# Two sets of load buffers at the end, and wider node matmuls, in a two-layer graph network kernel

**Profiler page.** The page is one execution under the profiler, slowest core; times in us unless marked ns, Lnnn a source line. Parts: engine busy times, 40 slices in busy tenths (PEclk is TensorE's granted clock), DMA queues, the critical chain, the costliest instruction groups (busy, mean ns, idle before and its releaser), DMA issues.

```text
span 3572.1 us, 69285 instructions
## 1 busy us (share of the span) xinstructions
PE 2766.7 (77%) x11356; PEld 1631.3 (46%) x11356; DVE 2316.0 (65%) x4992; ACT 2042.4 (57%) x6516; POOL 2241.2 (63%) x1670
## 2 busy tenths in 40 slices
PE   2678888888888888978888788877877878878342
PEld 1444444444444446844444444444444444444142
DVE  5078888888888885336666666666666666666334
ACT  2544444444444442247777777777777777877222
POOL 0067777777777771017777777777777777777500
PEclk9999999999999996569999999999999999999755
DMA  4544444444444442039999999999999999999954
GB/s 103 175 111 112 111 110 111 111 111 112 110 111 112 112 109 22 10 80 178 178 179 176 184 180 182 180 180 179 179 180 181 181 182 178 185 180 180 164 127 98
DMA packets 470977, 504.09 MB, mean 141 GB/s; under 512 B 122196, under 2 KB 451297, under 8 KB 470809
## 3 DMA queue, kind: packets, MB, share of 16 engines
q0 software_dynamic: 159744, 272.74, 46.0%
q1 hardware_dynamic: 278444, 176.24, 20.8%
q10 hardware_dynamic: 32746, 54.66, 5.0%
HBM read 257.16 MB, written 271.82 MB: 148 GB/s over the span
## 4 chain that ended last, share of the span: by engine, by line
SPq 37%; issue 12%; PE 5%; DMA 5%; DVE 2%; ACT 1%; POOL 1%; ACTq 0%; DVEq 0%; POOLq 0%
SPq L503 8%; SPq L514 8%; SPq L517 7%; SPq L504 4%; SPq L515 4%; SPq L518 4%; DMA acc<-sums 3%; PE pq L624 2%; PE pw L624 2%; DMA sums<-acc,where 1%; SPq L369 1%; PE pq L656 0%; DMA one<-table 0%; DMA one<-ids 0%; DVE acc L1357 0%
## 5 line engine op out<-in xcount | busy, mean ns | idle before, releaser
L611 POOL DMA_INDIRECT sums<-acc,where x832 | 1323.2, 1590 | 677.0 <-issue 419.7
L600 POOL DMA_INDIRECT one<-table,one x832 | 917.3, 1102 | 441.4 <-issue 192.8
L913 ACT ACTIVATE two<-st,sh_r 128x160 f32<-128x160 f32 x2496 | 866.8, 428 | 26.4
L624 PE MATMUL pq<-acc,one 128*128 128x481 f32 x1664 | 874.5, 609 | 5.8 <-ACT acc L925 5.3
L624 PE MATMUL pq<-two,one 128*125 128x449 f32 x1664 | 689.1, 557 | 3.7 <-DVE two L1204 3.7
L624 PE MATMUL pq<-one 125*128 125x160 f32 (+1 forms) x1666 | 321.3, 343 | 336.1 <-DVE one L1260 175.3
L624 PE MATMUL pw<-fc,hT 64*128 64x192 f32 (+1 forms) x3328 | 438.8, 384 | 155.1 <-DVE two L1204 154.3
L624 PEld LDWEIGHTS pq<-one 125*128 125x128 f32 (+1 forms) x1666 | 266.6, 213 | 494.0 <-DMA one<-table 468.2
L624 PEld LDWEIGHTS pw<-fc,hT 64*128 64x128 f32 x3328 | 295.1, 201 | 377.2 <-DVE two L1204 189.1
L624 PEld LDWEIGHTS pq<-two,one 128*125 128x125 f32 x1664 | 297.6, 189 | 291.9 <-issue 285.1
L1216 DVE COPY acc<-pq 128x481 f32<-128x481 f32 x208 | 137.0, 659 | 422.4 <-PE pq L624 327.4
(11 more groups left out here) (191 smaller groups left out, 3311.4 us busy)
## 6 DMA issues: line engine op xcount, KB each, us to landing
one<-ids SPq DMA_DIRECT2D x416, 128.0 KB
one<-table SPq DMA_DIRECT2D x416, 80.0 KB
one<-ordered SPq DMA_DIRECT2D x416, 64.0 KB
ordered<-in_edge_attr ACTq DMA_DIRECT2D x200, 125.0 KB
sums<-sT ACTq DMA_DIRECT2D x200, 117.2 KB
acc<-sums SPq DMA_DIRECT2D x20, 1050.0 KB
one<-table,one POOLq DMA_INDIRECT x832
sums<-acc,where POOLq DMA_INDIRECT x832
```

The lines of the kernel that those rows point to most:

```text
L600: pool.indirect_dma_start(gath[:, u % SL, t * F:(t + 1) * F], None, table0, bass.IndirectOffsetOnAxis(ap=i_ap, axis=0)).then_inc(gathered[ ...
L611: pool.indirect_dma_start(sums[t], bass.IndirectOffsetOnAxis(ap=where[:, u % DEEP, t:t + 1], axis=0), agg[:, u % DEEP, t, 0:MW], None, com ...
L624: return nc.tensor.matmul(o, l, r, start=start, stop=stop)
L913: last = nc.scalar.activation(gsh[:, u2 % 2, t, m * F:(m + 1) * F], xs[:, u2 % 2, t, :], ACT.Copy, scale=sh_r[:, bass.ds(s2 * (T * 3) + (t ...
```

**Timings so far.**

| | us |
|---|---|
| median of 3 runs | 3571.9 (3566.1 to 3572.05) |
| the profiled execution's own time | 3573.8 |
| its span | 3572.1 |

**Computes.**

```python
# layer 0
sc   = [x0 @ Wsc0 * a, x1 @ Wsc1 * a]              # residual columns
f    = [x0 @ Wl1_0 * a, x1 @ Wl1_1 * a]            # table that edges gather from
mid  = products(mlp(edge_scalars), f[edge_src], edge_attr_sh)
n    = segment_mean(mid, edge_dst)
x    = layernorm(x + sc + (n_s @ Wa * a) * conv(n))
# layer 1
skip = [s @ W_skip0, v @ W_skip1]                  # residual columns
tab  = [s @ W_nl0,   v @ W_nl1]                    # table
tp   = products(mlp(edge_feature), tab[dst], edge_attr)
agg  = segment_sum(tp, src) / 32
out  = [agg_s @ W_out_s, agg_v @ W_out_v] + skip
x    = layernorm(x + [silu(out_s[:64]), sigmoid(out_s[64:]) * out_v])
```

**Change tried.** Three things. First, there are two sets of load buffers, taken in turn; the second set lies partly in tiles that are no longer used. Loads of groups 0 and 1 start at once, the load of group g + 2 is issued ahead of the store of group g, and the loops of SyncE and VectorE over the five groups are written out. Second, the table and the residual columns are laid side by side in PSUM so that a node block needs two matmuls instead of four; ScalarE's evictions follow the new columns (three instead of two a block in layer 0). Third, the one column of `Wa` is put beside the 64 of `Wl2_s`, in one matmul instead of two, and a product on VectorE is split in two.

```diff
+WS = (S, 96)
-        got = cut(acc, 0, BN, T, GB, MW)
+        GOT = GB * MW
+        got = [[cut(acc, t * GOT, BN, GB, MW) for t in range(T)],
+               [cut(acc, T * GOT, BN, GB, MW), cut(one, 0, BN, GB, MW), cut(one, GOT, BN, GB, MW), cut(x_sb, 0, BN, GB, MW)]]
...
             def fetch(g):
                 for t in range(T):
-                    if not before(g, 1):
-                        sp.wait_ge(folded, g * 3 - (2 if t == 0 else 1 if t == 2 else 0))
-                    spread_start(sp, got[:, t, :, :],
-                                 sums[t][0:N, :].rearrange("(b p) f -> p b f", p=BN)[:, bass.ds(g * GB, GB), :], got_in[t])
+                    if g >= 2:
+                        sp.wait_ge(folded, (g - 1) * 3 - (2 if t == 0 else 1 if t == 2 else 0))
+                    spread_start(sp, got[g % 2][t], sums[t][0:N, :].rearrange("(b p) f -> p b f", p=BN)[:, g * GB:g * GB + GB, :], got_in[g % 2][t])
...
             fetch(0)
             fetch(1)
-            put(0)
-            with sp.Fori(1, NG - 1) as g:
-                fetch(g + 1)
+            for g in range(NG):
+                if g + 2 < NG:
+                    fetch(g + 2)
                 put(g)
-            put(NG - 1)
...
         def node_columns(k):
-            w = node_s[k].shape[1]
-            return [(node_s[k][:, 0:S], 0, 0), (node_v[k][:, 0:96], 1, S),
-                    (node_s[k][:, S:w], 0, F), (node_v[k][:, 96:192], 1, F + w - S)]
+            return [(node_s[k][:, :], 0, 0), (node_v[k][:, :], 1, WS[k] + S)]
...
-                        sw = S if k == 0 else 96
-                        mm(po[:, q, 0:sw], sT[0:96, q % 2, 0:BN], out_s[k][:, 0:sw])
-                        if k == 0:
-                            mm(po[:, q, F:F + 1], sT[0:96, q % 2, 0:BN], out_s[0][:, S:S + 1])
+                        sw = S + 1 if k == 0 else 96
+                        mm(po[:, q, 0:sw], sT[0:96, q % 2, 0:BN], out_s[k][:, :])
...
+                    ws = WS[k]
                     if k == 0:
-                        nc.scalar.activation(t_out, pa[0:BN, j % 2, 0:F], ACT.Copy, scale=a).then_inc(s_ev[k], 1)
-                        nc.scalar.activation(s_out_, pa[0:BN, j % 2, F:F + KEEP[k]], ACT.Copy, scale=a).then_inc(s_ev[k], 1)
+                        nc.scalar.activation(t_out, pa[0:BN, j % 2, ws:ws + F], ACT.Copy, scale=a).then_inc(s_ev[k], 1)
+                        nc.scalar.activation(side[:, bass.ds(b * SIDE, ws)], pa[0:BN, j % 2, 0:ws], ACT.Copy, scale=a)
+                        nc.scalar.activation(side[:, bass.ds(b * SIDE + ws, 96)], pa[0:BN, j % 2, ws + F:ws + F + 96], ACT.Copy, scale=a).then_inc(s_ev[k], 1)
                     else:
-                        nc.scalar.copy(t_out, pa[0:BN, j % 2, 0:F]).then_inc(s_ev[k], 1)
-                        nc.scalar.copy(s_out_, pa[0:BN, j % 2, F:F + KEEP[k]]).then_inc(s_ev[k], 1)
+                        nc.scalar.copy(t_out, pa[0:BN, j % 2, ws:ws + F]).then_inc(s_ev[k], 1)
+                        nc.scalar.copy(side[:, bass.ds(b * SIDE, SIDE)].rearrange("p (i w) -> p i w", i=2),
+                                       pa[0:BN, j % 2, 0:2 * (ws + F)].rearrange("p (i w) -> p i w", i=2)[:, :, 0:96]).then_inc(s_ev[k], 1)
...
-                tt(tm[:, :, 0:F], po[:, :, 0:F], small[:, 4, :].unsqueeze(2).to_broadcast([BN, GB, F]), ALU.mult).then_inc(C, 1)
+                tt(tm[:, :, 0:S], po[:, :, 0:S], small[:, 4, :].unsqueeze(2).to_broadcast([BN, GB, S]), ALU.mult)
+                tt(tm[:, :, S:F], po[:, :, S + 1:F + 1], small[:, 4, :].unsqueeze(2).to_broadcast([BN, GB, 96]), ALU.mult).then_inc(C, 1)
...
             def stage_last_sums(g):
-                for a, n in ((0, 1), (2, 2)):
-                    for t in (a, a + 1):
-                        dve.wait_ge(got_in[t], g * 32 + 32)
-                    tt(got[:, a + 1, :, :], got[:, a + 1, :, :], got[:, a, :, :], ALU.add).then_inc(folded, 1)
+                G = got[g % 2]
+                for i in (0, 2):
+                    for t in (i, i + 1):
+                        dve.wait_ge(got_in[g % 2][t], g // 2 * 32 + 32)
+                    tt(G[i + 1], G[i + 1], G[i], ALU.add).then_inc(folded, 1)
...
-            staggered(dve, stage_last_sums, last_stage)
+            for g in range(NG):
+                stage_last_sums(g)
+                if g >= 1:
+                    last_stage(g - 1)
+            last_stage(NG - 1)
```

More of the change, by code:

```diff
@@ L333, in gnn_kernel @@
         landed = [sem(f"landed{t}") for t in range(T)]
-        got_in = [sem(f"got_in{t}") for t in range(T)]
+        got_in = [[sem(f"got_in{k}{t}") for t in range(T)] for k in range(2)]
         folded = sem("folded")
@@ L416, in _ @@
             sp.dma_start(raw_s[:, 1, :], Wsc0).then_inc(s_w, 16)
-            sp.dma_start(node_s[1][:, 0:S], W_nl0).then_inc(s_w, 16)
-            sp.dma_start(node_s[1][:, S:S + 96], W_skip0).then_inc(s_w, 16)
+            sp.dma_start(node_s[1][:, 96:96 + S], W_nl0).then_inc(s_w, 16)
+            sp.dma_start(node_s[1][:, 0:96], W_skip0).then_inc(s_w, 16)
             for h in range(2):
@@ L811, in node_prep_group @@
                     t_out = staging[:, bass.ds(b * F, F)]
-                    s_out_ = side[:, bass.ds(b * SIDE, KEEP[k])]
+                    ws = WS[k]
                     if k == 0:
                         a = attr[:, bass.ds(b, 1)]
-                        nc.scalar.activation(t_out, pa[0:BN, j % 2, 0:F], ACT.Copy, scale=a).then_inc(s_ev[k], 1)
-                        nc.scalar.activation(s_out_, pa[0:BN, j % 2, F:F + KEEP[k]], ACT.Copy, scale=a).then_inc(s_ev[k], 1)
-                    else:
-                        nc.scalar.copy(t_out, pa[0:BN, j % 2, 0:F]).then_inc(s_ev[k], 1)
-                        nc.scalar.copy(s_out_, pa[0:BN, j % 2, F:F + KEEP[k]]).then_inc(s_ev[k], 1)
+                        nc.scalar.activation(t_out, pa[0:BN, j % 2, ws:ws + F], ACT.Copy, scale=a).then_inc(s_ev[k], 1)
+                        nc.scalar.activation(side[:, bass.ds(b * SIDE, ws)], pa[0:BN, j % 2, 0:ws], ACT.Copy, scale=a)
+                        nc.scalar.activation(side[:, bass.ds(b * SIDE + ws, 96)], pa[0:BN, j % 2, ws + F:ws + F + 96], ACT.Copy, scale=a).then_inc(s_ev[k], 1)
+                    else:
+                        nc.scalar.copy(t_out, pa[0:BN, j % 2, ws:ws + F]).then_inc(s_ev[k], 1)
+                        nc.scalar.copy(side[:, bass.ds(b * SIDE, SIDE)].rearrange("p (i w) -> p i w", i=2),
+                                       pa[0:BN, j % 2, 0:2 * (ws + F)].rearrange("p (i w) -> p i w", i=2)[:, :, 0:96]).then_inc(s_ev[k], 1)
                     if aside and j >= GB - 3:
@@ L952, in _ @@
             inv8, inv32 = S ** -0.5, V ** -0.5
-            nc.scalar.mul(node_s[0][:, 0:S], raw_s[:, 0, :], inv8)
-            nc.scalar.mul(node_s[0][:, S:2 * S], raw_s[:, 1, :], inv8)
+            nc.scalar.mul(node_s[0][:, S:2 * S], raw_s[:, 0, :], inv8)
+            nc.scalar.mul(node_s[0][:, 0:S], raw_s[:, 1, :], inv8)
             for m in range(3):
@@ L1334, in between @@
                 after(4)
-                tt(small[:, 4, :].unsqueeze(2), po[:, :, F:F + 1], small[:, 3, :].unsqueeze(2), ALU.mult).then_inc(C, 1)
+                tt(small[:, 4, :].unsqueeze(2), po[:, :, S:S + 1], small[:, 3, :].unsqueeze(2), ALU.mult).then_inc(C, 1)
                 after(6)
-                tt(tm[:, :, 0:F], po[:, :, 0:F], small[:, 4, :].unsqueeze(2).to_broadcast([BN, GB, F]), ALU.mult).then_inc(C, 1)
+                tt(tm[:, :, 0:S], po[:, :, 0:S], small[:, 4, :].unsqueeze(2).to_broadcast([BN, GB, S]), ALU.mult)
+                tt(tm[:, :, S:F], po[:, :, S + 1:F + 1], small[:, 4, :].unsqueeze(2).to_broadcast([BN, GB, 96]), ALU.mult).then_inc(C, 1)
                 after(7)
@@ L1352, in stage_last_sums @@
             def stage_last_sums(g):
-                for a, n in ((0, 1), (2, 2)):
-                    for t in (a, a + 1):
-                        dve.wait_ge(got_in[t], g * 32 + 32)
-                    tt(got[:, a + 1, :, :], got[:, a + 1, :, :], got[:, a, :, :], ALU.add).then_inc(folded, 1)
-                if not before(g, 1):
+                G = got[g % 2]
[4 more added lines that the diff above has]
+                if g >= 1:
                     dve.wait_ge(s_at[1], g * GB)
                 dve.wait_ge(folded, g * 3 + 2)
-                a, c = got[:, 1, :, :], got[:, 3, :, :]
+                a, c = G[1], G[3]
                 av, cv, sv = (t[:, :, 96:MW].rearrange("p b (m w) -> p b m w", m=3) for t in (a, c, st[:, :, :]))
```

**Forecast.** The prediction took loads to set the pace at the end and TensorE between the layers. Its terms, 52 - 6 + 18 + 8 - 3 = 69 us, gave 3502 us, range 3474 to 3530 us.

**Outcome.** Run time went down by 2.9%.

The changed kernel takes 3462.5 us (median of 4 runs, 3455.2 to 3479.5) against 3569.0 us, a ratio of 0.9708 (95% interval 0.9671 to 0.9746).

The account below looks back on a forecast made before the run.

Parts of the forecast that it names:

- 3 x (41.9 - 24.4) = 52 us go, less an estimated 6: At the end: two buffer sets keep loads in flight, three groups go from 41.9 to 24.4 us each, less 6 us.
- The 6 us for stores that share the stream: At the end: an estimated 6 us of the loads' gain is lost because stores now share the stream.
- The tail of 34 us: At the end: the 34 us behind the last fold stay as they are.
- the extra ScalarE eviction in the first preparation may cost 3 us: First node preparation, before the first gather: the added ScalarE eviction may cost 3 us.
- -26 forecast: Stage between the layers: 26 us shorter, 18 from wider node matmuls and 8 from the one-column matmul.
- 18 forecast: Node matmuls between the layers: two wide ones in place of four save 0.7 us x 25 = 18 us.
- the one-column matmul: Between the layers: it carries half of 0.96 us of weight loads; about 0.3 us x 25 = 8 us go.
- a fixed cost of each matmul: Node matmuls between the layers: 0.61 us for 64 columns, 0.66 for 96, so most of the time is fixed.
- 0.7 us a block: Node blocks between the layers: matmuls of 160 and 192 columns at 0.85 and 1.0 us in place of 2.59 us.

**Why the direction was right and the size too small.**

**Main cause.** Of the 111 us between the two profiled spans, 67 come from the end, 30 from the stage between the layers, 14 from the first node preparation. At the end the cause is the order of issue on SyncE: before, a load stood behind a store that waits for a group's whole norm, and the DMA engines were idle for 17.4 us (share 0.00) before the load of group 2 was issued, and for 18 us before each of the next two. With the load put ahead of the store and still one set of buffers, the end took 152.5 us in place of 207.8; with both sets but the load behind the store, 206.4 us. With the whole load change alone in the kernel before, the kernel took 0.9835 of its time (0.9816 to 0.9854), about 59 us less. So the order makes 55 us by itself, the second set 1 us by itself and, once the order is right, another 8 to 12 (the end took 144.7 us with the load change alone, 140.7 in the changed kernel). That last share is read from the stages; the whole times with one set and with two have overlapping intervals. The Trainium skill, page "DMA: Bandwidth & Descriptors", section "Anatomy of one DMA — SWDGE (gpsimd) path", says that semaphore waits happen on the issuing sequencer before dispatch and not in the DMA engines. The trace agrees, for transfers that SyncE issues: 0 GB/s while SyncE waits at the store.

**The step that failed first: the gain of the loads, "3 x (41.9 - 24.4) = 52 us go, less an estimated 6".** Before, each of the last three groups took 41.9 us; the prediction let them come 24.4 us apart, as the second group came behind the first. The mechanism was right, the size was not. 24.4 us was taken for the pace of loads that follow without a gap. It was the pace of one buffer set: over these 24.4 us the DMA share was 0.80 at 177 GB/s, and for 5 us of them 0.21, since parts of the second load waited for folds. With two sets the five loads took 107.1 us at a share of 1.04 and 235 GB/s, 21.4 us a group. So each of the last three groups went from 41.9 to 20.8 us, 63 us in all, and the first two gave another 3.6 (48.4 to 44.8 us from the first issue to the second fold of group 1). The 6 us for stores that share the stream were not seen: the 107.1 us hold the stores between the loads too. The tail of 34 us stayed, as forecast.

**The step that failed second: "the extra ScalarE eviction in the first preparation may cost 3 us", and nothing else there.** The prediction priced the merged matmuls only between the layers, though the same function makes layer 0's table; the stage got 14.0 us shorter, not 3 longer. In the first group of five blocks TensorE paced the blocks there too: the starts of the evictions of successive blocks lie 2.54 us apart before (first fence) and 1.65 us after (second fence), and ScalarE waits for TensorE in both.

```profile
64.38 0.39 ACT L815 ACTIVATE xp<-pq,attr 125x160 f32<-125x160 f32 x1 [1.85 <-PE pq L624]
...
66.92 0.39 ACT L815 ACTIVATE xp<-pq,attr 125x160 f32<-125x160 f32 x1 [1.85 <-PE pq L624]
```

```profile
62.31 0.39 ACT L814 ACTIVATE xp<-pq,attr 125x160 f32<-125x160 f32 x1 [0.82 <-PE pq L625]
...
63.96 0.39 ACT L814 ACTIVATE xp<-pq,attr 125x160 f32<-125x160 f32 x1 [0.82 <-PE pq L625]
```

That would be 0.89 us x 25 = 22 us; 14 came through. The other 8 were lost in the four later groups, where ScalarE also copies edge features between the evictions. In the second group of the changed kernel the evictions of the last two blocks start 2.30 and 2.50 us after that of the block before, without a wait for TensorE:

```profile
93.38 0.39 ACT L814 ACTIVATE xp<-pq,attr 125x160 f32 x1 [0.81 <-PE pq L625]
...
95.68 0.40 ACT L814 ACTIVATE xp<-pq,attr 125x160 f32 x1
...
98.18 0.39 ACT L814 ACTIVATE xp<-pq,attr 125x160 f32 x1
```

So ScalarE took over as the pace there, and from the first eviction of one such group to that of the next it was 22.8 us before and 20.3 after, 2.5 us less in place of 5 x 0.89 = 4.4. With the third eviction kept but four alternating matmuls a block the first gather came at 189.7 us against 189.5, so there that eviction is free. With the wide matmuls three of the five evictions in each later group start without a wait, so it may lie on the path there; that was not tried. By the starts it adds 0.14 us a block, an estimate of 2 us over those 12.

**What held: the stage between the layers**, -29.6 us for -26 forecast. A block went from 2.59 to 1.76 us, 0.83 us x 25 = 21 us for 18 forecast, and the one-column matmul gave 9 us for 8: with it merged and the four alternating matmuls kept the stage took 153.7 us in place of 162.8.

**What it did not see: the gain of the node matmuls has two causes.** With four matmuls in pairs on the same stationary operand a block took 2.11 us, with four that alternate 2.59, with two wide ones 1.76. So 0.48 us, more than half, is the price of alternating, and 0.35 us the price of having four rather than two. The prediction took a fixed cost of each matmul for the whole; that its 0.7 us a block came near the 0.83 is in part luck. The kernel before with only the order of its four matmuls changed was 0.9948 of itself (0.9930 to 0.9965), 12 us less between the layers and 7.5 us less before the first gather; a block took 2.16 us there. Whether it is the change of operand or the change from 64 to 96 rows that costs was not tried: the two go together here.

**What bounds the end now.** After the second group VectorE waits 3.65 and 1.26 us for loads, 4.9 us of 62, and the DMA share is 1.00 to 1.06 from group to group: loads and VectorE's chain keep nearly the same pace there.

**What to carry to other kernels.**

Before adding a second buffer, look at what stands in front of the load on its issuing engine: a store that waits for the end of a computation holds back every load behind it, and moving the load ahead of it took 55 of the 67 us here with no new memory. A pace read between two transfers is the pace without gaps only if the DMA share of that stretch is full. When one function serves two stages, price it in both and ask in each which engine sets the pace once the first is faster, and order matmuls so that those on the same stationary operand follow one another.

**What the runs showed of the hardware.**

Alternating between two stationary operands cost 0.48 us a block of four matmuls, in fp32 with 125 operand columns at 64 to 96 moving columns (0.43 us in the kernel before with only the order changed). A block in pairs changes the operand twice, an alternating one four times, so each further change cost about 0.24 us. Widening is cheap: 128, 160 and 192 columns took 0.72, 0.83 and 0.93 us, 3.3 ns a column. The alternation and the 160 columns were timed between the layers, at a granted clock of 0.50, the lower of its two levels (1.2 GHz), the 128 columns in the first preparation, the 192 in both.

The profile gives a clock of 1.00 for the first preparation, the upper level (2.4 GHz), but the durations there are those of the lower. One weight load of 125 columns took 308 ns on average in the first preparation and 308 ns between the layers, and 187 ns (with 128 rows in place of 96) in the edge steps of layer 0, where the clock was 1.00. The matmul of 64 columns took 0.61 us in both preparations. The trace's first record of the clock is at 219.2 us, behind the first gather, so nothing on record bears out the 1.00 ahead of it. Groups of weight loads of the kernel before, with busy time and mean ns of one: from 60 to 76 us, from 1440 to 1500 us, and from 1000 to 1040 us:

```profile
L624 PEld LDWEIGHTS pq<-node_v,xT 96*125 96x125 f32 x20 | 4.9, 308 | 1.1
```

```profile
L624 PEld LDWEIGHTS pq<-node_v,xT 96*125 96x125 f32 x40 | 9.8, 308 | 2.8 <-issue 1.7
```

```profile
L624 PEld LDWEIGHTS pq<-two,one 128*125 128x125 f32 x56 | 9.9, 187 | 9.5 <-issue 9.5
```

The Trainium skill, page "TensorE: Matmul & The Clock Gate", section "LDWEIGHTS (loading the stationary operand)", gives a load's time as its columns over 1.2, in ns; for 125 columns that makes an estimate of 104 ns. These fp32 loads took 308 and 187 ns, so here the measurement decides.
